# Splitting the attention output into two halves straight from PSUM on VectorE

## The edit

VectorE computes the low half of the head's output in one instruction from the bank and the high half. The float32 copy, its buffer and its semaphore are gone, and so is the subtraction on GpSimd. TensorE waits for the low half instead of the copy before it writes the bank again. In VectorE's order the new instruction of head s-1 stands in step s behind the diagonal add of block 3 and ahead of the row maximum of block 1; that of the last head stands at the end of the unit, ahead of the copies of the last decays. The cosine product no longer waits for the low half.

```diff
@@ GpSimd
-            def out_low(c, h):
-                pool.wait_ge(o_whole_ready, G * c + h + 1)
-                pool.wait_ge(o_high_ready, G * c + h + 1)
-                nc.gpsimd.tensor_tensor(o_t[1][:, h, :], o_whole, o_t[0][:, h, :], ALU.subtract).then_inc(o_t_ready, 1)
...
-                    if c is not None:
-                        out_low(c, s)
@@ ScalarE
-            def out_copy(c, h, a):
+            def out_copy(c, h):
                 act.wait_ge(attended, G * c + h + 1)
                 act.wait_ge(projected, NT * c)
                 nc.scalar.activation(o_t[0][:, h, :], out_ps[:], ACT.Copy, scale=O_SCALE).then_inc(o_high_ready, 1)
-                act.wait_ge(o_t_ready, G * c + h)
-                if a is not None:
-                    act.wait_ge(rot_ready, a + 1)
-                nc.scalar.activation(o_whole, out_ps[:], ACT.Copy, scale=O_SCALE).then_inc(o_whole_ready, 1)
@@ VectorE
-            def rope_cosines(a, i, heads):
-                if heads:
-                    dve.wait_ge(o_t_ready, heads)
+            def rope_cosines(a, i):
                 dve.wait_ge(rot_ready, a)
...
+            def out_low(c, h):
+                dve.wait_ge(o_high_ready, G * c + h + 1)
+                nc.vector.scalar_tensor_tensor(out=o_t[1][:, h, :], in0=out_ps[:], scalar=O_SCALE, in1=o_t[0][:, h, :],
+                                               op0=ALU.mult, op1=ALU.subtract).then_inc(o_t_ready, 1)
...
                         diagonal(c, s, 3, g % 2)
+                        if s:
+                            out_low(c, s - 1)
                         row_max(c, s, 1)
...
                         split_low(STAGES + s)
+                if c is not None:
+                    out_low(c, G - 1)
                 if prepare:
                     decays(NT * ua + NT - 1)
@@ TensorE, in turn_probs (block 2) and in attend
-                    pe.wait_ge(o_whole_ready, G * c + h)
+                    pe.wait_ge(o_t_ready, G * c + h)
```

More of the change, by code:

```diff
@@ L75, in attention_phase @@
         parts = sb("parts", [P, 2, QK])
-        o_whole = parts[:, 0, 0:SEQ]
         spare = sb("spare", [P, 1])
@@ L171, in attention_phase @@
         o_high_ready = sem("o_high_ready")
-        o_whole_ready = sem("o_whole_ready")
         o_t_ready = sem("o_t_ready")
@@ L491, in unit @@
                     if c is not None:
-                        out_copy(c, s, NT * ua + s if prepare else None)
+                        out_copy(c, s)
                     else:
@@ L696, in unit @@
                         feature_max(NT * ua + s)
-                        rope_cosines(NT * ua + s, s, 0 if c is None else G * c + s)
+                        rope_cosines(NT * ua + s, s)
                     if c is not None and g and s == 0:
```

## What the kernel has to compute

```python
def _forward(hidden_states, Wq, Wk, Wv, Wo):      # 512 wide, 16 heads, 4 key heads, 128 per head
    q = hidden_states @ Wq; k = hidden_states @ Wk; v = hidden_states @ Wv
...
    def step(S, inp):
        q_t, k_t, v_t, g_t = inp
        S = S * jnp.exp(g_t)[..., None] + k_t[..., None] * v_t[..., None, :]
        o_t = jnp.einsum('bhk,bhkv->bhv', q_t, S)
        return (S, o_t)
...
    attn = jax.nn.softmax(scores, axis=-1)
    y = jnp.einsum('bhqk,bkhd->bqhd', attn, sv)
    o = 0.5 * y + 0.5 * o_gla
    o = o.reshape(b, n, H * D).astype(hidden_states.dtype)
    return o @ Wo
```

## Where the time went without the edit

| | before |
|---|---|
| median of 3 runs | 2872.15 us (2871.76 to 2872.34) |
| profiled execution, its own time | 2872.15 us |
| its span | 2869.7 us |
| TensorE matmuls busy | 2592.1 us (90%) |
| VectorE busy | 1936.6 us (67%) |
| ScalarE busy | 1554.0 us (54%) |
| GpSimd busy | 1549.3 us (54%) |

### One profiled run, no edit

The page is one execution under the profiler, slowest core; times in us unless marked ns, Lnnn a source line. Parts: engine busy times, 40 slices in busy tenths (PEclk is TensorE's granted clock), DMA queues, the critical chain, the costliest instruction groups (busy, mean ns, idle before and its releaser), DMA issues. The chain is left out here.

```text
span 2869.7 us, 52448 instructions
## 1 busy us (share of the span) xinstructions
PE 2592.1 (90%) x16740; PEld 1703.5 (59%) x16740; DVE 1936.6 (67%) x4731; ACT 1554.0 (54%) x4655; POOL 1549.3 (54%) x1623
## 2 busy tenths in 40 slices
PE   3899999999999999999999999999984899979882
PEld 2566666666666666666666666666653444447661
DVE  5677667677776776777677767767754777747661
ACT  4566556655655555666566555656543333237661
POOL 3556445655655564566556545655520566646663
PEclk9899999999999999999999999999996999989996
DMA  4500000000000000000000000000002222339985
GB/s 169 186 1 16 1 30 1 16 30 1 1 16 31 1 16 28 3 1 16 30 1 2 15 31 1 1 31 1 1 1 107 94 69 68 132 117 272 265 231 147
DMA packets 65355, 156.78 MB, mean 55 GB/s; under 512 B 13367, under 2 KB 14647, under 8 KB 64256
## 3 DMA queue, kind: packets, MB, share of 16 engines
q1 hardware_dynamic: 48624, 132.91, 13.6%
q0 software_dynamic: 16384, 16.33, 3.1%
q10 hardware_dynamic: 80, 4.19, 0.4%
HBM read 120.31 MB, written 81.40 MB: 70 GB/s over the span
## 5 line engine op out<-in xcount | busy, mean ns | idle before, releaser
L403 ACT ACTIVATE prob<-score_ps,neg_max 128x512 f32<-128x512 f32 (+3 forms) x512 | 271.8, 531 | 308.1 <-DVE neg_max L566 278.6
L280 POOL TENSOR_TENSOR parts<-qk,rope 128x640 f32<-128x640 f32 x128 | 197.0, 1539 | 383.1 <-issue 326.2
L793 PE MATMUL out_ps<-prob_t,val 128*128 128x512 f32 (+3 forms) x1024 | 302.3, 438 | 14.0 <-ACT prob_t L409 13.1
L768 PE MATMUL score_ps<-kr_t,qr_t 128*128 128x512 f16 (+3 forms) x1536 | 284.7, 300 | 13.0 <-ACT prob L403 11.2
L574 DVE TENSOR_SCALAR prob<-prob,inv_sum 128x512 f32<-128x512 f32 (+3 forms) x512 | 273.7, 535 | 18.0
L793 PEld LDWEIGHTS out_ps<-prob_t,val 128*128 128x128 f32 x1024 | 185.4, 191 | 127.6 <-issue 62.1
L445 ACT ACTIVATE soft<-qk,neg_top 128x128 f32<-128x128 f32 x640 | 247.1, 387 | 5.5 <-DVE neg_top L588 2.1
L566 DVE TENSOR_REDUCE neg_max<-score_ps 128x1 f32<-128x512 f32 (+3 forms) x512 | 237.4, 483 | 7.1 <-PE score_ps L770 0.9
L309 POOL TENSOR_TENSOR decay<-keys 128x512 f32<-128x512 f32 x128 | 134.0, 1047 | 167.0 <-DVE keys L616 167.0
L835 PE MATMUL qkv_ps<-wq_high,x_t_high 128*128 128x512 f16 x512 | 195.8, 382 | 15.8 <-DVE wkv_low L514 15.8
L318 POOL TENSOR_TENSOR k_dec<-decay,keys 128x512 f32<-128x512 f32 x128 | 163.0, 1273 | 68.7 <-ACT decay L461 68.7
(11 more groups left out here) (267 smaller groups left out, 7701.0 us busy)
## 6 DMA issues: line engine op xcount, KB each, us to landing
held_expert_w<-in_L_ffn_W_gate_dram SPq DMA_DIRECT2D x32, 512.0 KB
held_expert_w<-in_L_ffn_W_up_dram SPq DMA_DIRECT2D x32, 512.0 KB
held_expert_w<-in_L_ffn_W_down_dram SPq DMA_DIRECT2D x32, 512.0 KB, 7.7
rows<-const_empty_dram SPq DMA_DIRECT2D x1, 10560.0 KB, 38.8
e_xg<-rows SPq DMA_DIRECT2D x32, 330.0 KB
x_in<-_attn_hidden_states_dram SPq DMA_DIRECT2D x8, 1024.0 KB, 5.5
x_acc<-_attn_hidden_states_dram SPq DMA_DIRECT2D x8, 1024.0 KB, 5.5
x<-x_acc SPq DMA_DIRECT2D x8, 1024.0 KB, 4.4
```

What stands on the lines that cost most here:

```text
L280: nc.gpsimd.tensor_tensor(parts[:, 1, :].rearrange("p (h d) -> p h d", d=HALF), qk[:].rearrange("p (h d) -> p h d", d=HALF), rope[:, i, 1: ...
L403: nc.scalar.activation(prob[:, i % 2, 0:w], score_ps[i % 2][:, 0:w], ACT.Exp, bias=neg_max[:, j:j + 1], accum_out=row_sum[:, j:j + 1]).the ...
L768: nc.tensor.matmul(score_ps[i % 2][:, 0:w], qr_t[p][:, q_, h, i * P:(i + 1) * P], kr_t[p][:, k_, 0:w], start=(n == 0), stop=False)
L793: nc.tensor.matmul(out_ps[:, j * P:SEQ], val[p][:, j, :], prob_t[:, j, j * P:SEQ], start=(j == 0), stop=False, skip_group_check=True)
```

## Measured

New time over old: 1.0091, so slower.

| | before | after |
|---|---|---|
| median | 2872.24 us (2871.76 to 2874.37, 4 runs) | 2896.86 us (2893.43 to 2900.33, 4 runs) |
| profiled execution, its own time | 2872.15 us | 2896.66 us |
| its span | 2869.7 us | 2894.5 us |
| TensorE matmuls busy | 2592.1 us (90%) | 2608.8 us (90%) |
| VectorE busy | 1936.6 us (67%) | 1995.9 us (69%) |

The ratio after to before is 1.0091, 95% interval 1.0079 to 1.0102: slower by 0.9%. The two medians alone give 1.0086; 39 executions of the kernel after are on record, and their median is 2898.91 us.

A forecast was written before the change was run, and what follows sets the result against it. TensorE was taken to bound the attention stage; -1.3 us (buffer wait) + 3.4 us (next-sequence units) + 1.5 us (last unit) made about 4 us slower, less what rounding hides: 2875 us, 8 times in 10 between 2868 and 2886.

The forecast's parts named there:

- TensorE bounds the stage, so a shift on VectorE is hidden: Attention stage, 110 to 2150 us: TensorE busy 1976 of 2040 us, so only changes to its waits reach the end.
- the last unit: Final attention unit, with no projections to hide behind: three heads at 0.5 us, 1.5 us slower.
- Units with key head 1 are plain: Unstated assumption: loss in units preparing the next sequence was counted for 24 steps only, with nothing for key head 1.
- the relief: VectorE's 128x256 normalisation: 0.76 us beside GpSimd's subtraction, 0.35 us with GpSimd idle, so 0.4 us comes back.
- Some 0.14 us of wait in each of 24 steps with key head 2, 3.4 us in all: Units preparing the next sequence: the subtraction does not cover the normalisation, so TensorE waits 0.14 us in 24 steps, 3.4 us.
- No new wait for the bank, and 1.3 us of its old wait gained: TensorE's bank: low half ready 0.2 us before the next probabilities load; the old buffer wait, 1.3 us in all, is gained.
- the price of the instruction: New 128x512 VectorE instruction out of PSUM, ahead of the row maximum: the like form took 0.69 us.
- the slack of 0.2 us in plain units: Low half of the queries: a shift of 0.2 us is left, just using up the slack before the state update's load.
- work taken from ScalarE and GpSimd would bring no gain of its own: Per head, a 0.59 us ScalarE pass and a 1.16 us GpSimd subtraction go; TensorE waits for neither.

## Looking back

### Why the prediction was wrong

The forecast was 2875 us, within 0.2% of before, with 2868 to 2886 us as its range; 2896.86 us was measured. The attention runs in 32 units, one for each sequence and key head (0 to 3), with one step for each of four query heads. In the units with key head 1 VectorE also takes the layer norm statistics of the next sequence, in those with key head 2 the low half of its input (a split); units without such work, as all of the last sequence, are called plain here.

The main cause: in the units with key head 1 and 2 VectorE's queue had no slack left, so the new 0.68 us instruction, which takes 0.60 us of that queue, lengthened 35 of their 48 steps by 0.48 to 0.75 us and 7 by 0.3 us; the 6 of the last sequence, which carry no side work, lost 0.09 us at most. That is 22.8 us in all. With the old copy and subtraction put back in those units alone the kernel took 2874.51 us. With one more VectorE instruction at the same places of the kernel before, and no new wait for TensorE, the steps with key head 1 grew by 0.60 us just the same (the whole kernel took 2938.25 us, because that instruction, with both inputs in SBUF, mostly took 1.33 us and delayed the plain units too). The wait for the bank `out_ps`, which TensorE reuses once the low half is done, is a second limit right behind the first, as told below.

**TensorE bounds the stage, so a shift on VectorE is hidden.** This step failed where it mattered. The loss did reach the end through waits of TensorE, but the forecast took these to stay nearly as they were. It was read from the busy share, 1976 of 2040 us, an average over unlike units, and from the slack of one plain unit. What shows the slack is what ends VectorE's wait in each round. The product with the decays (q_dec) waits either for TensorE's transposes, and then VectorE is ahead, or for ScalarE's exponential of the decays, which VectorE's own copy of the keys had released (through GpSimd, which takes their differences), and then VectorE's round is the longer one. In the kernel before, the totals of that wait (us, times, longest):

```profile
DVE q_dec L632 <- PE tr_ps L875: 37.2, 54, 0.9
DVE q_dec L632 <- ACT decay L461: 19.9, 39, 0.6
```

and after the change:

```profile
DVE q_dec L617 <- ACT decay L448: 47.0, 93, 0.5
```

Before, 39 of 93 rounds had no slack left, and after it none had. Of the 39, 21 are the steps with key head 1 and 14 the second and third with key head 2, and these are the 35 that lost 0.48 us or more. The other 4 lie in plain units and lost 0.1 us at most. One of the 35, with key head 1:

```profile
709.70 0.69 DVE L519 BATCH_NORM_STATS2 bn<-x_in 128x6 f32<-128x512 f32 x1
710.30 0.28 DVE L582 TENSOR_TENSOR prob_t<-prob_ps,local 128x128 f32<-128x128 f32 x1
710.49 0.42 DVE L566 TENSOR_REDUCE neg_max<-score_ps 128x1 f32<-128x256 f32 x1
...
711.79 0.35 DVE L574 TENSOR_SCALAR prob<-prob,inv_sum 128x256 f32<-128x256 f32 x1
...
716.25 0.69 DVE L632 TENSOR_TENSOR q_dec<-tr_ps,decay 128x512 f32<-128x512 f32 x1 [0.51 <-ACT decay L461]
```

and the same step after the change:

```profile
719.06 0.69 DVE L506 BATCH_NORM_STATS2 bn<-x_in 128x6 f32<-128x512 f32 x1
719.66 0.27 DVE L569 TENSOR_TENSOR prob_t<-prob_ps,local 128x128 f32<-128x128 f32 x1
719.86 0.68 DVE L643 SCALAR_TENSOR_TENSOR o_t_low<-out_ps,o_t_high 128x512 f16<-128x512 f32 x1
720.45 0.41 DVE L553 TENSOR_REDUCE neg_max<-score_ps 128x1 f32<-128x256 f32 x1
...
721.70 0.35 DVE L561 TENSOR_SCALAR prob<-prob,inv_sum 128x256 f32<-128x256 f32 x1
...
726.16 0.69 DVE L617 TENSOR_TENSOR q_dec<-tr_ps,decay 128x512 f32<-128x512 f32 x1 [0.50 <-ACT decay L448]
```

From the statistics to q_dec it is 6.55 us before and 7.10 us after. VectorE nowhere stood idle for TensorE in between, and the step as a whole went from 13.55 to 14.10 us.

What a kind of unit lost goes with the normalisation that follows the new instruction (128x256, L574 before, L561 after). In plain units it fell from 0.75 to 0.35 us (in 50 of the 51 steps ahead of the last unit), since GpSimd no longer subtracts beside it, and gave back 0.4 of the 0.6 us. With key head 1 it took 0.35 us before and after, so nothing came back. With key head 2 it rose from 0.39 to 0.54 us in all 21 steps, the last of GpSimd's normalisation of the next input running beside it. (With the new instruction moved behind the row maximum it began 1.13 us into that work of GpSimd, for 1.67 us below, and took 0.35 us; why the place matters stays open.) There the way from the input's split to the low half of the queries grew by 0.64 us (5.46 to 6.10 us):

```profile
800.38 2.07 POOL L331 TENSOR_SCALAR x_in<-x_in,mv,rstd 128x512 f32<-128x512 f32 x1
802.05 0.54 DVE L561 TENSOR_SCALAR prob<-prob,inv_sum 128x256 f32<-128x256 f32 x1
```

**Units with key head 1 are plain.** The forecast took this without saying so: of the units that prepare the next sequence it counted 24 steps, those of one key head. This was the costliest omission, 11.9 us that the sum did not have. It had read one unit with key head 3 and took all but those with key head 2 to be like it. Those with key head 1 carry 0.69 us of statistics in the same queue. That also removed the relief, since the statistics had moved the normalisation behind the subtraction on GpSimd. With the statistics cut to 8 columns these steps fell from 13.90, 14.11 and 14.60 us to 13.38, 13.58 and 14.06 us.

**Some 0.14 us of wait in each of 24 steps with key head 2, 3.4 us in all.** That the relief fails there was right, the size was not: 10.9 us, in 21 steps. The first step of such a unit, which still had slack before, lost 0.29 us, the second and third 0.62 us each. The sum also had nothing for the 0.15 us by which the normalisation grew.

**No new wait for the bank, and 1.3 us of its old wait gained.** The first held in plain units (the load came at 1102.22 us, the low half was done at 1101.90). Elsewhere it did not: the load into the bank stood still 14.0 us in 38 steps. That is not a cost on top of the 22.8 us, for the bank comes free late because the low half stands behind the statistics or the input's split in VectorE's queue. Nor did the gain of 1.3 us come: the matmuls' wait for the copy, all of it in the last unit, became one of 2.4 us for the low half, 2.1 us of it there. When the instruction was moved behind the row maximum, VectorE's queue had its slack back in every round, but TensorE's wait for the low half grew from 2.4 to 19.2 us, the steps with key head 1 lost as much as before the move, and the kernel took 2891.16 us. So freeing the queue alone does not bring the time back.

**Right:** the price of the instruction (0.69 forecast, 0.68 us measured), the slack of 0.2 us in plain units and the relief of 0.4 us from GpSimd's silence (47 of the 51 steps of plain units ahead of the last unit changed by 0.11 us or less), the last unit (1.5 us forecast, 1.0 us measured), and that work taken from ScalarE and GpSimd would bring no gain of its own: 53 and 147 us less busy, and no kind of step got shorter.

On the normalisation, the Trainium skill, "SBUF — State Buffer", section "Who interferes with whom", says that VectorE shares a pair of ports with GpSimd as an exclusive lock, taken by `tensor_scalar` in its two-port mode and contended by VectorE instructions with two SBUF inputs while GpSimd reads, but not by those with at most one SBUF input outside that mode. The traces agree: 0.76 us for the normalisation beside GpSimd's subtraction and 0.35 us alone; 1.33 for 0.73 us for the extra instruction with two SBUF inputs; and the new instruction, with one input in PSUM, took 678 to 693 ns in all 128 cases, beside a product of GpSimd too (at 1101.22 us beside one of 1.15 us begun at 1100.85).

### What to carry to other kernels

Where two engines pass work round in a loop, busy shares do not say which sets the pace; look at what ends the follower's wait, step kind by step kind, and count how many rounds already end on the follower's own chain. In those rounds an added instruction cost about its full slot here (0.54 to 0.64 us, for a slot of 0.60 us, in 33 of 35 rounds), whatever was taken from other engines, unless a neighbour in the same queue got shorter by it. Read the slack in every kind of unit the schedule has, not in one, since a queue of 0.69 us of side work is enough to turn it to nothing. And look for the limit right behind the first: here the bank's wait took over as soon as the queue was freed.

### What else the runs showed of the hardware

The granted clock of TensorE dipped for some microseconds within the stage. In the profiled execution after, busy time and granted clock (the figure behind GpSimd's) in one stretch:

```profile
373.00:378.50 5.50, 5.50 (x23) 3.79 (x24) 4.21 (x11) 3.53 (x15) 3.10 (x4) 0.69 0.00 0
```

The mean clock was 0.69 there and 1.00 in the stretches on both sides (366 to 373 and 378 to 383 us), and the passage to the next unit in which it lies took 27.70 us where its like took 26.01 us. It happened twice in this execution, both times right behind a wait of TensorE of 1.03 us, while the same passage of another sequence, with the same wait, had no dip and took 26.01 us. Two other kernels, the one before with the extra instruction and the one with the old way in two units, each had it once in such a passage (mean clock 0.69 from 1718.5 to 1724 us, and 0.72 from 1409 to 1415 us), behind the same wait of 1.03 us, the kernel before not at all. It is 3.4 of the 29.6 us, by the luck of one execution; what decides when it comes stays open. So does the 4.7 us that the part behind the attention took less.
